# Linear attention's last product: one batch at a time, or both batches of a pair chunk by chunk in turn

### What does this kernel compute?

```python
def _L0_xattn_ref(q, k, v, Wq, Wk, Wv, Wo, bo, g):   # q: layernorm(x), k = v = ctx; (32, 64, 512)
    ...
    qh = jax.nn.softmax(qh, axis=-2) * SCALE
    kh = jax.nn.softmax(kh, axis=-1)
    context = jnp.einsum('bhdn,bhen->bhde', kh, vh)
    out = jnp.einsum('bhde,bhdn->bhen', context, qh)
    out = out.reshape(b, HIDDEN, -1)
    out = jnp.einsum('bcn,oc->bon', out, Wo) + bo[None, :, None]
    norm = jnp.maximum(jnp.sqrt(jnp.sum(out * out, axis=1, keepdims=True)), 1e-12)
    return out / norm * g * np.sqrt(DIM)

x = x + _L0_xattn_ref(_layernorm(x, axis=-1), ctx_4096, ctx_4096, ...)
x = x + _L0_ffn_ref(_layernorm(x, axis=-1), ...)
x = x + _L1_xattn_ref(_layernorm(x, axis=-1), ctx_4096, ...)   # 8 groups of 4 heads of 128
x = x + _L1_ffn_ref(_layernorm(x, axis=-1), ...)
```

### Which lines change?

`output` takes a pair instead of a batch: the matmuls of the two batches alternate, chunk by chunk, each into its own half of the partitions of `op0`. `store_output` evacuates all 128 partitions in one instruction. In the order of TensorE and of ScalarE the first output of each pair falls out, and the pair's stands where the second one stood; the waits are counted in pairs, and `mix` waits for the scaling of the matrix before it.

```diff
-    project:2.3 output:0 transpose_q:1.0 project:3.0 transpose_k:2.0 transpose_q:1.1 context:1.2 context:1.3
+    project:2.3 transpose_q:1.0 project:3.0 transpose_k:2.0 transpose_q:1.1 context:1.2 context:1.3
...
-    transpose_k:2.3 project:3.3 context:2.1 output:1 context:2.2 transpose_k:3.0 transpose_q:2.0 context:2.3
+    transpose_k:2.3 project:3.3 context:2.1 output:0 context:2.2 transpose_k:3.0 transpose_q:2.0 context:2.3
...
-    transpose_q:3.0 output:2 transpose_q:3.1 context:3.2 context:3.3 transpose_q:3.2 transpose_y:0
-    context_keys:0 mix:3 transpose_q:3.3 router_and_low:0 output:3 context_project:2 transpose_low:0
+    transpose_q:3.0 transpose_q:3.1 context:3.2 context:3.3 transpose_q:3.2 transpose_y:0
+    context_keys:0 mix:3 transpose_q:3.3 router_and_low:0 output:1 context_project:2 transpose_low:0
...
             def mix(n):
 
                 pe.wait_ge(S["g_copied"], n + 1)
-                at_least(pe, S["o_stored"], n)
+                at_least(pe, S["m_scaled"], n)
+                at_least(pe, S["o_stored"], n // 2)
...
-            def output(n):
-
-                pe.wait_ge(S["m_scaled"], n + 1)
-                pe.wait_ge(S["qt_copied"], HC * (n + 1))
+            def output(p):
+
+                pe.wait_ge(S["m_scaled"], 2 * (p + 1))
+                pe.wait_ge(S["qt_copied"], HC * 2 * (p + 1))
                 for c in range(HC):
-                    mm = nc.tensor.matmul(op0[rows(n % 2), :], mT[n % 2][:, c, :], qxT[n % 2][:, c, :], start=(c == 0),
-                                          stop=(c == HC - 1))
+                    for b in range(2):
+                        mm = nc.tensor.matmul(op0[rows(b), :], mT[b][:, c, :], qxT[b][:, c, :], start=(c == 0),
+                                              stop=(c == HC - 1))
                 mm.then_inc(S["o_done"], 1)
...
             def copy_q(n, j):
 
                 act.wait_ge(S["tq_done"], HC * n + j + 1)
-                at_least(act, S["o_done"], n - 1)
+                at_least(act, S["o_done"], n // 2)
...
-            def store_output(n):
-
-                r = rows(n % 2)
-                act.wait_ge(S["o_done"], n + 1)
-                nc.scalar.activation(pair_rows(obuf, n // 2, r), op0[r, :], ACT.Identity,
-                                     bias=bo[r, :]).then_inc(S["o_stored"], 1)
+            def store_output(p):
+
+                act.wait_ge(S["o_done"], p + 1)
+                nc.scalar.activation(pair_of(obuf, p), op0[:], ACT.Identity, bias=bo[:]).then_inc(S["o_stored"], 1)
```

More of the change, by code:

```diff
@@ L81 @@
     copy_k:1.2 exp_k:2.1 exp_q:1.3 copy_k:1.3 context_high:2 exp_q:2.0 exp_k:2.2 exp_q:2.1 store_context:1
-    exp_k:2.3 store_output:0 copy_q:1.0 exp_q:2.2 copy_k:2.0 copy_q:1.1 exp_q:2.3 context_high:3 copy_q:1.2
+    exp_k:2.3 copy_q:1.0 exp_q:2.2 copy_k:2.0 copy_q:1.1 exp_q:2.3 context_high:3 copy_q:1.2
     copy_g:1 copy_k:2.1 store_context:2 exp_k:3.0 copy_q:1.3 copy_k:2.2 exp_k:3.1 exp_q:3.0 weights:0
-    store_context:3 copy_k:2.3 exp_k:3.2 exp_q:3.1 exp_k:3.3 store_output:1 square:0 copy_k:3.0 exp_q:3.2
+    store_context:3 copy_k:2.3 exp_k:3.2 exp_q:3.1 exp_k:3.3 store_output:0 square:0 copy_k:3.0 exp_q:3.2
     exp_q:3.3 copy_g:2 copy_q:2.0 weights:1 copy_k:3.1 weights:2 context_evacuate:0 copy_q:2.1 copy_q:2.2
-    copy_k:3.2 copy_q:2.3 context_evacuate:1 normalise_y:0 copy_k:3.3 copy_q:3.0 copy_q:3.1 store_output:2
-    copy_g:3 copy_q:3.2 copy_y:0 copy_q:3.3 weights:3 router_exp:0 store_output:3 square:1 copy_low:0
+    copy_k:3.2 copy_q:2.3 context_evacuate:1 normalise_y:0 copy_k:3.3 copy_q:3.0 copy_q:3.1
+    copy_g:3 copy_q:3.2 copy_y:0 copy_q:3.3 weights:3 router_exp:0 store_output:1 square:1 copy_low:0
     context_keys:0 weights:4 context_evacuate:2 kq_high:0.0 kq_high:0.1 normalise_z:0 context_keys:1
@@ L333, in _ @@
             load_context_weights(RAW_STAGES)
-            sp.wait_ge(S["o_stored"], HB)
+            sp.wait_ge(S["o_stored"], HP)
             for s in range(2):
@@ L548, in queries @@
                 if i == 0:
-                    pe.wait_ge(S["o_stored"], HB)
+                    pe.wait_ge(S["o_stored"], HP)
                 if group == 0:
@@ L766, in store_context @@
                     S[f"ct_stored{n % 2}"], 16)
-            def store_output(n):
-                r = rows(n % 2)
-                act.wait_ge(S["o_done"], n + 1)
-                nc.scalar.activation(pair_rows(obuf, n // 2, r), op0[r, :], ACT.Identity,
-                                     bias=bo[r, :]).then_inc(S["o_stored"], 1)
+            def store_output(p):
+                act.wait_ge(S["o_done"], p + 1)
+                nc.scalar.activation(pair_of(obuf, p), op0[:], ACT.Identity, bias=bo[:]).then_inc(S["o_stored"], 1)
             def square(p):
-                act.wait_ge(S["o_stored"], 2 * (p + 1))
+                act.wait_ge(S["o_stored"], p + 1)
                 if p == 0:
@@ L1206, in scale_mix @@
                 dve.wait_ge(S["krec_done"], n + 1)
-                at_least(dve, S["o_done"], n - 1)
+                at_least(dve, S["o_done"], n // 2)
                 for r in range(2):
@@ L1449, in context_columns @@
     return context[:, pair, :, :, (1 - s) * SEQ:(2 - s) * SEQ]
-def pair_rows(t, p, r):
-    return t[r, p, :]
 def context_rows(b):
```

### What does the profiler show before the change?

The page is one execution under the profiler, slowest core; times in us unless marked ns, Lnnn a source line. Parts: engine busy times, 40 slices in busy tenths (PEclk is TensorE's granted clock), DMA queues, the critical chain, the costliest instruction groups (busy, mean ns, idle before and its releaser), DMA issues.

```text
span 289.9 us, 4964 instructions; the slowest of 8 cores (287.1 to 289.9 us)
## 1 busy us (share of the span) xinstructions
PE 261.6 (90%) x1558; PEld 217.9 (75%) x1558; DVE 204.9 (71%) x414; ACT 206.0 (71%) x536; POOL 196.8 (68%) x222
## 2 busy tenths in 40 slices
PE   0558899997999759999899999999999999999895
PEld 0436676777577746989788898889888989988684
DVE  1897999999632865768776668665766576778863
ACT  2387898985765756999868787778778877577520
POOL 2548889978802895998968778877887788322460
PEclk9995999999999997999999999999999999999999
DMA  5485001220005983134550552355326520941001
GB/s 131 141 266 171 5 19 36 74 61 12 2 0 159 260 268 114 18 124 149 182 181 5 181 170 73 127 177 175 119 69 182 183 71 5 221 155 61 0 2 72
DMA packets 14009, 32.06 MB, mean 111 GB/s; under 512 B 5792, under 2 KB 6560, under 8 KB 13984
## 3 DMA queue, kind: packets, MB, share of 16 engines
q1 hardware_dynamic: 9536, 30.17, 34.4%
q10 hardware_dynamic: 4448, 1.57, 2.1%
HBM read 30.17 MB, written 0.52 MB: 106 GB/s over the span
## 4 chain that ended last, share of the span: by engine, by line
PE 76%; POOL 7%; DVE 7%; ACT 4%; issue 2%; DMA 2%; SPq 1%; ACTq 0%; POOLq 0%; DVEq 0%
PE tqp L1464 6%; PE tqp L1466 5%; PE tqp L1465 5%; PE op L1464 5%; PE op L446 5%; PE op L1466 5%; PE op L1465 5%; PE kp L590 4%; PE tkp L407 3%; PE kp L574 2%; PE gmp L1466 2%; PE gmp L1465 2%; PE gmp L1464 2%; PE qp L602 2%; PE qp L1464 2%
## 5 line engine op out<-in xcount | busy, mean ns | idle before, releaser
L1051 POOL TENSOR_TENSOR l_wkq<-raw_kq,l_wkq 128x768 fp32r<-128x768 f32 x32 | 60.4, 1891 | 8.4 <-ACT l_wkq L857 8.4
L911 ACT ACTIVATE p_exp<-kp,bias 128x128 f32<-128x128 f32 x64 | 22.7, 366 | 10.5 <-DVE bias L1346 10.5
L1464 PE MATMUL op<-l_wkq,latent_t 128*128 128x512 f32 x64 | 27.5, 430 | 0.7 <-DVE qs L1336 0.7
L1464 PE MATMUL tqp<-l_wo,oT 128*128 128x512 f32 x64 | 26.5, 414 | 0.9 <-issue 0.9
L857 ACT ACTIVATE l_wkq<-raw_kq 128x768 fp32r<-128x768 f32 x32 | 26.8, 843 | 0.3
L1076 POOL TENSOR_TENSOR p_norm<-p_exp,prec 128x512 f32<-128x512 f32 x16 | 21.8, 1365 | 7.5 <-DVE prec L1352 7.4
L1329 DVE TENSOR_REDUCE q_ss<-q_sq 128x4 f32<-128x512 f32 x16 | 11.0, 685 | 21.8 <-ACT q_sq L887 21.8
L1465 PE MATMUL op<-l_wkq,latent_t 128*128 128x512 f32 x64 | 25.5, 398 | 0.0
L1466 PE MATMUL op<-l_wkq,latent_t 128*128 128x512 f32 x64 | 25.5, 398 | 0.0
L1466 PE MATMUL tqp<-l_wo,oT 128*128 128x512 f32 x64 | 25.3, 395 | 0.0
L1465 PE MATMUL tqp<-l_wo,oT 128*128 128x512 f32 x64 | 25.2, 394 | 0.0
(11 more groups left out here) (241 smaller groups left out, 893.5 us busy)
## 6 DMA issues: line engine op xcount, KB each, us to landing
raw_kq<-in_l_w SPq DMA_DIRECT2D x16, 768.0 KB, 5.0
raw_kv<-in_l_w SPq DMA_DIRECT2D x8, 512.0 KB, 8.0
obuf<-in_l_w SPq DMA_DIRECT2D x8, 512.0 KB, 5.6
raw_wo<-in_l_w SPq DMA_DIRECT2D x8, 512.0 KB, 4.0
context_t<-c_parts ACTq DMA_DIRECT2D x4, 256.0 KB, 3.1
raw_kq<-in_f_wq SPq DMA_DIRECT2D x3, 256.0 KB, 6.0
raw_kq<-in_f_sc SPq DMA_DIRECT2D x3, 256.0 KB, 8.3
xres<-in_x SPq DMA_DIRECT2D x2, 256.0 KB, 4.5
```

Source lines behind the costliest of these rows:

```text
L911: last = nc.scalar.activation(pe_[:, a, :], sp_[:, a * P:(a + 1) * P], ACT.Exp, bias=bias[:, a:a + 1], scale=L1_SCALE, accum_out=psum_[:, ...
L1051: nc.gpsimd.tensor_tensor(kq(group, 1, q * KQ_PIECE, KQ_PIECE), raw_piece(raw_kq, q, KQ_PIECE), plain(kq(group, 0, q * KQ_PIECE, KQ_PIECE) ...
L1464: nc.tensor.matmul(out, stationary[0], moving[0], start=first, stop=False)
```

### How fast was the old version?

| | before |
|---|---|
| time, median of 3 (lowest to highest) | 291.91 us (291.7 to 292.52) |
| span of the profiled execution (slowest core; all cores 287.1 to 289.9) | 289.9 us |
| TensorE matmuls (PE) busy | 261.6 us, 90% |
| VectorE (DVE) busy | 204.9 us, 71% |
| ScalarE (ACT) busy | 206.0 us, 71% |
| GpSimd (POOL) busy | 196.8 us, 68% |
| chain of waits, share of the span | PE 76%, POOL 7%, DVE 7%, ACT 4% |

### What happened to the run time?

Slower: a run takes 1.4% more time than it did.

The changed kernel is slower: 296.79 us (median of 4, 295.99 to 297.09) against 292.22 us before on the same chip, a ratio of 1.0142 with a 95% interval of 1.0117 to 1.0166. That is 4.1 us (3.4 to 4.9). The forecast was 287.9 us.

A forecast was written before the change was run, and what follows sets the result against it. The prediction took TensorE and VectorE to share the limit early and TensorE alone to bind late; savings of 0.7 to 1 and 3.2 us, about 4 us off 291.9, gave 287.9 us, range 285.8 to 292.1.

The forecast's parts named there:

- the overlap: In the pair's product on TensorE, both column halves run together: some 4.0 us in place of 7.2, held at 7 in 10.
- The one store for both halves: At ScalarE's output store, one store instead of two adds a few tenths of a us at most.
- a shift here reaches the end: After 34 to 88 us, TensorE is busy 69.27 of 70 us, so an earlier start should reach the end.
- 3.2 us saved where "TensorE alone is full": From 76 to 88.3 us, removing the product at 76.18 saves 3.65 - 0.4 = 3.2 us.
- 0.7 to 1 us saved early: From 34 to 60 us, removing the product at 42.92 saves 0.7 to 1 us, limited by VectorE's 0.7 us of idle time.
- The way to a slower kernel: Without overlap, about half of the 3.65 us at 76.18 falls idle on TensorE: 293.5 us; slower given 0.10.
- the 4 us forecast: Over the whole kernel, the early and late savings sum to about 4 us of 291.9.

### Why was the prediction wrong?

**The main cause.** The changed kernel took 4.1 us more (3.4 to 4.9), because TensorE's granted clock halved behind two gaps that the change left. The two products that were taken out of the order had been running while TensorE would otherwise have waited, 3.4 us for GpSimd's normalised queries and 3.0 us for a copy by ScalarE. Without them TensorE stands idle there, and the granted clock falls to 0.5, the level of 1.2 GHz: for 5.7 us from 47.3 to 53.0, and for some 3.4 us from 83.6 to 87.0, in the slowest core. Matmuls that take 0.23 us take 0.43 there. With the old first products issued again in these two places, their results unused and everything else as in the changed kernel, the clock stayed at 1.00 and the time was that of the kernel before, a ratio of 0.9999 (0.9969 to 1.0028), against 1.0142 (1.0117 to 1.0166) for the changed kernel. With only the first place filled it was 1.0026.

The clock in stretches of the changed kernel (length, TensorE busy, granted clock, DMA share, GB/s):

```profile
34.00:43.90 9.90, 9.86 (x60) 1.00 0.05 17
43.90:47.30 3.40, 0.06 (x1) 0.84 0.29 77
47.30:53.00 5.70, 5.66 (x20) 0.50 0.00 0
53.00:60.10 7.10, 7.10 (x46) 1.00 0.14 37
...
79.50:82.40 2.90, 0.03 (x1) 1.00 0.00 0
82.40:83.60 1.20, 1.12 (x7) 1.00 0.05 14
83.60:87.00 3.40, 3.40 (x15) 0.53 0.00 0
```

TensorE is fully busy at 1.00, idle for 3.4 us, and then fully busy at 0.50. The Trainium skill, page "TensorE: Matmul & The Clock Gate", section "Why this matters for your kernels", advises against longer idle gaps between bursts of matmuls, since the clock goes back to its lower level after them. This trace agrees, with 0.50 behind the first gap of 3.4 us and 0.53 behind the second of 3.0 us.

**Right: the overlap.** The forecast held, at 7 in 10 and with no row of the kernel before to show it, that the two halves of the columns would run side by side and a pair take about 4.0 us instead of 7.2. It took 3.58 us. "Tiles operate independently", says the Trainium skill, page "TensorEngine Tiling (Array Packing)", section "Key Properties"; the trace agrees, with 16 passes in the 3.58 us that 8 had taken. The one store for both halves takes 0.69 us, as that of one half did, and from the product's end to the sum of squares of the first pair it is 1.83 us in both kernels: that term, put at a few tenths at most, came out at nothing. Right as well was that a shift here reaches the end: the slowest core lost 3.56 us up to the two pairs' sums of squares, and that lies within the measured 3.4 to 4.9.

**Wrong: 3.2 us saved where "TensorE alone is full".** The forecast put the late saving, that of the first product of the second pair, at the product's whole length less 0.4 us. TensorE was busy 12.12 of 12.30 us from 76 to 88.3 us, and the forecast read this as the limit. A full engine limits only if what follows is ready earlier. Here the next transpose needed a copy by ScalarE, which ended 5.80 us after the `mix` of batch 2, the step that forms its matrix, in both kernels (78.87 and 82.43). From that `mix` to the transpose it was 6.68 us before (73.07 to 79.75) and 5.84 after (76.63 to 82.47). So the product was worth 0.84 us at that place, not 3.2. Where the clock held, with half of the old products put back, 0.57 us of that reached the pair's sum of squares.

**Wrong: 0.7 to 1 us saved early, with VectorE as the second limit.** The forecast took VectorE's idle time as what the first product's removal could gain. GpSimd's four steps of normalising, 4.2 us long in both kernels, were what the next transpose waited for, and the first product ran beside them. From the `mix` of batch 0 to that transpose it was 8.22 us before (38.21 to 46.43) and 8.10 after (39.24 to 47.34): 0.1 us.

**Missing: the clock.** No term of the sum asked what TensorE would do in the time set free. From those transposes to the sum of squares of their pair it was 15.63 and 11.50 us before, and 18.26 and 13.39 after, part of it at half the clock, where before it was full throughout. So gains of 0.1 and 0.8 us became losses of 2.5 and 1.05 us by the sums of squares. The way to a slower kernel that the forecast named, at 293.5 us, idle time where a product had filled the wait, was tied there to halves that do not overlap. The idle time came with full overlap, since moving the product away makes the gap, whatever the pair costs later.

**What the change could have given.** With half of the old product put back in each gap, so that gaps of 1.5 and 0.8 us were left, the clock held and the kernel took 291.6 us, 0.9963 (0.9942 to 0.9985) of the time before. So some 1 us of the 4 us forecast is there to be had (0.4 to 1.7), and the move as it was made costs more than that.

### What carries over to other kernels?

Before a matmul is made shorter or moved away, ask what the next instruction of TensorE waits for: if that comes no earlier, the work was filling a wait and its removal gains nothing, however full the engine looks. Then look at the length of the gap that it leaves, and at the granted clock behind gaps of that length in the same trace. Two products into different halves of the columns are best issued in turn, 3.65 us a pair against 5.42 one batch after the other. That a block lies on the chain of waits is not enough for a gain: the early product lay on it for 3.58 us, and its removal saved 0.1 us, since what the next transpose waited for came hardly earlier.

### What did the runs show of the hardware that was not expected?

- Two 64-column fp32 products of 128x512 overlap fully when issued chunk by chunk in turn (3.65 us a pair in TensorE's timeline, as one alone), and in part even one batch after the other (5.42 us, where 7.2 would be no overlap).
- A gap of 2.95 us was enough for the drop on all eight cores, as was one of 3.38 us, while 1.5 and 0.8 us were not. Gaps of about 2.1 us near 20 us, met in all these kernels, fall in between, so the length alone does not decide it: in the kernel before, the clock of 20 to 34 us was 0.76 on core 2 with a gap of 2.10 us and 1.00 on core 0 with one of 2.11 us.
- The fall does not come at the gap's end. In the slowest core of the changed kernel it set in within the first gap (0.84 in its mean), and behind the second one the clock was still 1.00 for 1.2 us, 1.12 of them busy with matmuls.
